# Latent attention in units of a quarter of the queries, with a prologue that starts from the latent

**Trace summary.** The page is one execution under the profiler, slowest core; times in us unless marked ns, Lnnn a source line. Parts: engine busy times, 40 slices in busy tenths (PEclk is TensorE's granted clock), DMA queues, the critical chain, the costliest instruction groups (busy, mean ns, idle before and its releaser), DMA issues.

```text
span 2975.5 us, 39584 instructions
## 1 busy us (share of the span) xinstructions
PE 2732.3 (92%) x14422; PEld 1629.0 (55%) x14423; DVE 1425.3 (48%) x3994; ACT 1096.7 (37%) x2108; POOL 312.3 (10%) x521
## 2 busy tenths in 40 slices
PE   7999988988999989998999989998999989996998
PEld 4566554345656553345656554344656553346997
DVE  3333566653343565643343566643333565644443
ACT  3443323443443422443443423443443423441221
POOL 1000010022000010122000010112000010123111
PEclk9999997998999997988999997988999997987999
DMA  3000000001000000001000000001000000022111
GB/s 94 11 11 1 15 1 1 1 13 40 17 6 1 15 1 1 1 13 40 17 6 1 15 1 1 1 13 40 17 6 1 15 1 1 1 120 85 53 53 39
DMA packets 32411, 56.84 MB, mean 19 GB/s; under 512 B 6980, under 2 KB 23442, under 8 KB 31858
## 3 DMA queue, kind: packets, MB, share of 16 engines
q1 hardware_dynamic: 27490, 41.56, 4.4%
q0 software_dynamic: 4752, 13.02, 1.2%
HBM read 40.24 MB, written 14.32 MB: 18 GB/s over the span
## 4 chain that ended last, share of the span: by engine, by line
PE 81%; DVE 8%; issue 4%; ACT 3%; POOL 1%; another core or an unknown queue 1%; DMA 0%; SPq 0%; DVEq 0%; ACTq 0%; POOLq 0%
PE ps L939 9%; PE ps L1146 9%; PE ps L911 8%; PE ps L884 7%; PE ps L1177 7%; PE ps L1191 5%; PE ps L869 5%; PE ps L929 4%; PE ps L1259 4%; PE ps L1273 4%; PE ps L894 4%; PE ps L1031 3%; PE ps L1049 2%; PE ps L840 1%; PE ps L1060 1%
## 5 line engine op out<-in xcount | busy, mean ns | idle before, releaser
L1146 PE MATMUL ps<-arena 32*128 32x512 f32 (+3 forms) x1536 | 485.9, 610 | 36.6 <-DVE arena L1528 27.5
L1361 DVE TENSOR_REDUCE neg_max<-ps 128x1 f32<-128x128 f32 (+7 forms) x256 | 193.9, 758 | 604.4 <-PE ps L914 549.9
L778 ACT ACTIVATE arena<-ps 128x1024 f32<-128x1024 f32 (+3 forms) x384 | 301.7, 810 | 473.4 <-PE ps L1177 471.4
L1177 PE MATMUL ps<-arena 32*128 32x512 f32 (+3 forms) x1536 | 334.7, 561 | 2.4 <-ACT arena L778 2.4
L911 PE MATMUL ps<-arena 128*128 128x512 f32 (+3 forms) x768 | 305.9, 510 | 25.6 <-ACT arena L700 20.4
L939 PE MATMUL ps<-arena 128*128 128x512 f32 (+3 forms) x768 | 318.0, 501 | 5.6 <-ACT arena L691 1.8
L1146 PEld LDWEIGHTS ps<-arena 32*128 32x128 f32 x1536 | 202.4, 214 | 179.9 <-DVE arena L1528 89.7
L691 ACT ACTIVATE arena<-ps 128x512 f32<-128x512 f32 (+3 forms) x384 | 187.8, 490 | 295.2 <-PE ps L929 293.2
L911 PEld LDWEIGHTS ps<-arena 128*128 128x128 f32 x768 | 144.5, 198 | 164.3 <-issue 131.1
L884 PE MATMUL ps<-turned_t,arena 128*128 128x512 f32 x512 | 229.9, 603 | 1.1 <-ACT turned_t L662 1.1
L1177 PEld LDWEIGHTS ps<-arena 32*128 32x128 f32 x1536 | 144.4, 201 | 152.6 <-ACT arena L778 76.4
(11 more groups left out here) (211 smaller groups left out, 3759.0 us busy)
## 6 DMA issues: line engine op xcount, KB each, us to landing
arena<-in_w_qkv SPq DMA_DIRECT2D x32, 384.0 KB, 3.1
arena<-in_w SPq DMA_DIRECT2D x2, 4096.0 KB, 17.7
xin<-in_x SPq DMA_DIRECT2D x5, 1024.0 KB, 5.5
xres_ids<-sorted_res SPq DMA_DIRECT2D x35, 129.0 KB, 2.2
xin<-sorted_rows SPq DMA_DIRECT2D x35, 128.0 KB
w_out<-in_w_out SPq DMA_DIRECT2D x1, 1024.0 KB
out<-xin,out_row POOLq DMA_INDIRECT x35, 2.8
sorted_res<-xin SPq DMA_DIRECT2D x4, 129.0 KB
```

What stands on the lines that cost most here:

```text
L778: nc.scalar.activation(mprobs_t[n % BUFS][:, 2 * pair:2 * pair + 2, lo:BANK], ps[:, bank:bank + 2, 0:BANK - lo], ACT.Exp).then_inc(mexp_do ...
L1146: nc.tensor.matmul(ps[:, MAX_BANK[m], 0:n], q_heads_t[rows_j, g, t * P:(t + 1) * P], k_heads_t[rows_j, g, c * BANK:c * BANK + n], start=Tr ...
L1177: last = nc.tensor.matmul(ps[:, 3 + j, 0:hi - lo], k_heads_t[rows_j, g, kb * P:(kb + 1) * P], q_heads_t[rows_j, g, lo:hi], start=True, sto ...
L1361: nc.vector.tensor_reduce(neg_max[:, par, t:t + 1], ps[:, buf:buf + 2, :].rearrange("p a n -> p (a n)")[:, 0:n], AX.X, ALU.max, negate=Tru ...
```

**Starting point.**

| | us |
|---|---|
| median of three runs | 2962.06 (2958.49 to 2963.42) |
| profiled execution, its span | 2977.31, 2975.5 |
| TensorE matmul busy | 2732.3 (92%) |
| VectorE, ScalarE, GpSimd busy | 1425.3, 1096.7, 312.3 |
| batch 0: rows normed for the latent attention, first projection on TensorE | 408.62 |
| batch 0: first chunk | 451.3 |
| batch 0: first item | 475.5 |
| batch 0: first turn of the next batch's rows, behind the last item | 643.82 |

**Reference program.**

```python
def mla_attention(x, Wq, Wdkv, Wuk, Wuv, Wo, ln_g, ln_b):   # 16 heads of 16, latent of 128
    q = (x @ Wq.T).reshape(b, t, N_HEADS, HEAD_DIM).transpose(0, 2, 1, 3)
    latent = layernorm(x @ Wdkv.T, ln_g, ln_b)
    k = (latent @ Wuk.T).reshape(b, t, N_HEADS, HEAD_DIM).transpose(0, 2, 1, 3)
    v = (latent @ Wuv.T).reshape(b, t, N_HEADS, HEAD_DIM).transpose(0, 2, 1, 3)
    q = apply_rope(q)      # [x1 * cos - x2 * sin, x1 * sin + x2 * cos]
    k = apply_rope(k)
    scores = jnp.einsum('bhqd,bhkd->bhqk', q, k) / np.sqrt(HEAD_DIM)
    scores = jnp.where(causal, scores, -jnp.inf)
    attn = jax.nn.softmax(scores, axis=-1)
    out = jnp.einsum('bhqk,bhkd->bhqd', attn, v).transpose(0, 2, 1, 3).reshape(b, t, D_MODEL)
    return out @ Wo.T
```

**Patch.** A unit is now a group and a quarter of the queries (256), and the units of one group follow one another: 16 units per batch for 8. An item is two blocks of 128 keys against 256 queries (128 in the second block on the diagonal), 40 items per batch for 48, each with twice as many matmuls of half the width; 320 score matmuls and 320 product matmuls per batch for 192 and 192, with the same columns in all. The causal clearing is one instruction per unit for four. 54 chunks run before the first item, for 38; the rest are still four to an item, now between the two blocks of a pair's scores. In the prologue the latent's projection comes first and its norm is read from PSUM, the copy of the latent by ScalarE is gone, keys and values are projected apart and keys first, rotations take two tiles in one instruction with two buffers, and the first six chunks are issued when half of the keys are turned. ScalarE's copies follow the new banks and order.

```diff
-UNITS = [(0, 0), (1, 0), (0, 1), (1, 1), (2, 1), (3, 1), (2, 0), (3, 0)]
+QUARTER = T // 4
+UNITS = [(g, q) for g in range(NG) for q in range(4)]
 FIRST_CHUNK = [0]
 FIRST_ITEM = [0]
-for _, c_ in UNITS:
-    FIRST_CHUNK.append(FIRST_CHUNK[-1] + GROUP * HALF * (c_ + 1))
-    FIRST_ITEM.append(FIRST_ITEM[-1] + HALF * (c_ + 1))
+for _, q_ in UNITS:
+    FIRST_CHUNK.append(FIRST_CHUNK[-1] + 2 * GROUP * (q_ // 2 + 1))
+    FIRST_ITEM.append(FIRST_ITEM[-1] + q_ + 1)
 CHUNKS, ITEMS = FIRST_CHUNK[-1], FIRST_ITEM[-1]
 MAX_SLOTS = CHUNKS + len(UNITS)
-LEAD, TURN_LEAD, TAKE_LEAD = 6, 3, 4
-ALONE = FIRST_CHUNK[2]
+TURN_LEAD, TAKE_LEAD = 3, 4
+ALONE = FIRST_CHUNK[4]
+ISSUED = ALONE + 6
...
-    (g, c), i = UNITS[u], s - FIRST_CHUNK[u]
-    if c == 0:
-        return g, (i - LEAD + 2) % GROUP, i // GROUP, 0
-    return g, (i - LEAD + 2) % GROUP, HALF + i // (2 * GROUP), (i // GROUP) % 2
+    (g, q), i = UNITS[u], s - FIRST_CHUNK[u]
+    j = (s - ISSUED + 2) % GROUP
+    if q < 2:
+        return g, j, 2 * q + i // GROUP, 0
+    return g, j, 2 * q + i // (2 * GROUP), (i // GROUP) % 2
...
+K_BANK = (0, 1, 6, 7)
 
 
 def chunks_by(n, block):
 
-    return min(ALONE + LEAD + 2 * (2 * n + block + 1), CHUNKS)
+    return min(ISSUED + 2 * (2 * n + block + 1), CHUNKS)
 
 
 def item_of(n):
 
     u = unit_of(FIRST_ITEM, n)
-    return (u, *UNITS[u], n - FIRST_ITEM[u])
+    g, q = UNITS[u]
+    p = n - FIRST_ITEM[u]
+    return u, g, q, p, (P if p == q else QUARTER)
...
-                    c = UNITS[u][1]
-                    for i in range(HALF):
-                        n = FIRST_ITEM[u] + HALF * c + i
-                        pool.wait_ge(mexp_done, b * (2 * ITEMS) + 2 * n + 2)
-                        pool.wait_ge(consts_made, MADE)
-                        nc.gpsimd.affine_select(mprobs_t[n % BUFS][:, :, i * P:(i + 1) * P], mprobs_t[n % BUFS][:, :, i * P:(i + 1) * P],
-                                                [[0, GROUP], [1, P]], ALU.is_ge, 0.0, base=0,
-                                                channel_multiplier=-1).then_inc(mdiag_done, 1)
+                    n = FIRST_ITEM[u + 1] - 1
+                    blocks = mprobs_t[n % BUFS].rearrange("p j (a x) -> p j a x", a=2)[:, :, :, 0:P]
+                    pool.wait_ge(mexp_done, b * (2 * ITEMS) + 2 * n + 2)
+                    pool.wait_ge(consts_made, MADE)
+                    nc.gpsimd.affine_select(blocks, blocks, [[0, GROUP], [0, 2], [1, P]], ALU.is_ge, 0.0, base=0,
+                                            channel_multiplier=-1).then_inc(mdiag_done, 1)
...
                 turn(TURN_LATENT)
-                for t in range(NT):
-
-                    if t % HALF == 0:
-                        turned(TURN_LATENT, t // HALF)
-                    if t >= 4:
-                        pe.wait_ge(mq_taken, b * NT + t - 3)
-                        pe.wait_ge(mlat_taken, b * NT + t - 3)
-                    for kt in range(KT):
-                        last = nc.tensor.matmul(ps[:, t % 4, 0:D + LAT], turned_t[:, kt, t * P:(t + 1) * P], mw_qd[:, kt, :],
-                                                start=(kt == 0), stop=(kt == KT - 1))
+                for n in range(2):
+                    turned(TURN_LATENT, n)
+                    for t in range(4 * n, 4 * n + 4):
+                        for kt in range(KT):
+                            last = nc.tensor.matmul(ps[:, n, (t % 4) * LAT:(t % 4 + 1) * LAT], turned_t[:, kt, t * P:(t + 1) * P],
+                                                    mw_qd[:, kt, D:D + LAT], start=(kt == 0), stop=(kt == KT - 1))
+                    last.then_inc(mlat_done, 1)
+                for i in range(NT // 2):
+                    for t in range(2 * i, 2 * i + 2):
+                        for kt in range(KT):
+                            last = nc.tensor.matmul(ps[:, 2 + i, (t % 2) * D:(t % 2 + 1) * D], turned_t[:, kt, t * P:(t + 1) * P],
+                                                    mw_qd[:, kt, 0:D], start=(kt == 0), stop=(kt == KT - 1))
                     last.then_inc(mq_done, 1)
+                for n in range(2):
+                    for t in range(4):
+                        pe.wait_ge(lat_ready, b * NT + 4 * n + t + 1)
+                        last = nc.tensor.transpose(ps[:, 6 + n, t * P:(t + 1) * P], lat_rows[:, 4 * n + t, :], ident[:])
+                    last.then_inc(lat_turned, 1)
+                for i in range(NT // 2):
+
+                    pe.wait_ge(lat_taken, b * 2 + i // 2 + 1)
+                    for t in range(2 * i, 2 * i + 2):
+                        last = nc.tensor.matmul(ps[:, K_BANK[i], (t % 2) * D:(t % 2 + 1) * D], lat_t[:, t * P:(t + 1) * P],
+                                                mw_kv[:, 0:D], start=True, stop=True)
+                    last.then_inc(mk_done, 1)
...
-                def item_scores(n, pair):
-
-                    u, g, c, kb = item_of(n)
-                    lo = max(kb * P, c * BANK)
-                    hi = (c + 1) * BANK
-                    if kb == 0 and pair == 0:
+                def item_scores(n, pair, first, end):
+
+                    u, g, q, p, more = item_of(n)
+                    if p == 0 and pair == 0:
                         pe.wait_ge(ms_taken, b * MAX_SLOTS + turn_count(u, TAKE_LEAD) + 1)
                     if n >= 1:
                         pe.wait_ge(mexp_done, b * (2 * ITEMS) + 2 * n - 1 + pair)
-                    for j in range(2 * pair, 2 * pair + 2):
-                        rows_j = slice(SLOT * j, SLOT * (j + 1))
-                        last = nc.tensor.matmul(ps[:, 3 + j, 0:hi - lo], k_heads_t[rows_j, g, kb * P:(kb + 1) * P],
-                                                q_heads_t[rows_j, g, lo:hi], start=True, stop=True)
+                    for kb in range(2):
+                        n_q = (QUARTER, more)[kb]
+                        for j in range(2 * pair, 2 * pair + 2):
+                            rows_j = slice(SLOT * j, SLOT * (j + 1))
+                            keys_at = (2 * p + kb) * P
+                            last = nc.tensor.matmul(ps[:, 3 + j, kb * QUARTER:kb * QUARTER + n_q],
+                                                    k_heads_t[rows_j, g, keys_at:keys_at + P],
+                                                    q_heads_t[rows_j, g, (q + 1) * QUARTER - n_q:(q + 1) * QUARTER], start=True, stop=True)
+                        if kb == 0:
+                            chunks(first, end)
                     last.then_inc(mst_done, 1)
...
-                def item_products(n):
-
-                    u, g, c, kb = item_of(n)
-                    lo = max(kb - 4 * c, 0) * P
-                    if kb == 0 and n > 0:
-                        pe.wait_ge(mout_taken, b * (2 * NG) + u)
-                    if kb // 4 == c:
-                        pe.wait_ge(mdiag_done, b * (NG * NT) + HALF * u + kb % 4 + 1)
-                    pe.wait_ge(mexp_done, b * (2 * ITEMS) + 2 * n + 2)
+                def item_products(n, kb):
+
+                    u, g, q, p, more = item_of(n)
+                    if kb == 0:
+                        if p == 0 and n > 0:
+                            pe.wait_ge(mout_taken, b * (NG * 4) + u)
+                        if p == q:
+                            pe.wait_ge(mdiag_done, b * len(UNITS) + u + 1)
+                        pe.wait_ge(mexp_done, b * (2 * ITEMS) + 2 * n + 2)
+                    n_q = (QUARTER, more)[kb]
                     for j in range(GROUP):
-                        last = nc.tensor.matmul(ps[SLOT * j:SLOT * (j + 1), 7, lo:BANK], mv_rows[:, kb, GROUP * g + j, :],
-                                                mprobs_t[n % BUFS][:, j, lo:BANK],
-                                                start=(kb == 0), stop=True, skip_group_check=True)
-                    last.then_inc(mpv_done, 1)
-
-                for use in range(2 * NG):
+                        last = nc.tensor.matmul(ps[SLOT * j:SLOT * (j + 1), 7, QUARTER - n_q:QUARTER],
+                                                mv_rows[:, 2 * p + kb, GROUP * g + j, :],
+                                                mprobs_t[n % BUFS][:, j, kb * QUARTER:kb * QUARTER + n_q],
+                                                start=(p == 0 and kb == 0), stop=True, skip_group_check=True)
+                    if kb == 1:
+                        last.then_inc(mpv_done, 1)
+
+                for use in range(NG):
                     turn_keys(use)
-                pe.wait_ge(mv_taken, b * NT + NT)
-                issued = ALONE + LEAD
-                chunks(0, issued)
+                chunks(0, 6)
+                for use in range(NG, 2 * NG):
+                    turn_keys(use)
+                chunks(6, ISSUED)
                 pe.wait_ge(kt_taken, b * (2 * NG) + 2 * NG)
                 pe.wait_ge(ms_taken, b * MAX_SLOTS + chunk_count(ALONE - 1, TAKE_LEAD) + 1)
+                issued = ISSUED
                 for n in range(ITEMS):
```

(147 more changed lines are left out.)

36 lines of the change are left out of this document (13 added, 23 removed).

**Forecast.** VectorE was taken to bound each batch up to the chunks, TensorE the items; first item 4 us earlier and items 12 us shorter make 16 per batch, 64 off 2962, about 2898. Predicted 2900 us, 8 in 10 between 2850 and 2950.

**Effect.** New time over old: 0.9858, so faster.

The kernel became faster: 2923.02 us (median of nine runs, 2912.26 to 2933.54) where the kernel before took 2962.74 beside it (ten runs, 2954.68 to 2979.25). The ratio is 0.9858, with a 95% interval of 0.9834 to 0.9881, or about 42 us less (40 by the two medians). The gain of 1.4% is clear of the noise. The profiled execution took 2926.56 us, its span is 2924.8.

The account below looks back on a forecast made before the run.

Parts of the forecast that it names:

- The prologue: Start of each batch, paced by VectorE: last rotation near 437 us instead of 447, chunks starting some 12 us earlier.
- A rotation of two tiles: VectorE before the chunks: about 1.9 us in place of 2.6, so 6 us less over eight.
- the norm no longer waits: VectorE before the chunks: the latent's norm no longer waits for a copy or splits the rotations; no size given.
- keys are ready sooner: Before the chunks: the keys are finished earlier than in the kernel before; no size given.
- Sixteen more lone chunks: Before the first item: 16 more chunks run alone, costing about 10 us more on VectorE per batch.
- The forecast's step to the first item: Between the lone chunks and the items: the first item starts about 4 us earlier.
- The items: Stretch paced by TensorE: 156 us per batch, 12 less than 168, with eight items fewer and 16 chunks gone.
- The strongest way to the other side: TensorE in the items: 480 more matmuls at some 40 ns cost 19 us per batch, ending near 2985; slower 0.11.
- the 16 of the other terms: Whole batch: the earlier first item and the shorter items together save 16 us per batch, 64 in four.
- fewer and wider phases: TensorE in the items: sixteen fewer pair phases of about 1 us, and the narrow items are gone.
- Splitting the products: TensorE in the items: twice 256 columns costs 0.15 to 0.2 us more than 512, near 5 us per batch.

**Why the prediction came out high in gain, and what carried the gain.**

The kernel took 2923.02 us where the forecast said 2900 with a range of 2850 to 2950: the direction held, the gain was 42 us (ratio 0.9858) where 62 were forecast. The main cause of the gain is the shorter prologue: with it alone, and units of half of the queries as before, the kernel took 0.9894 of the time before, 31 us less. The units of a quarter bring the other 11 us as the change has them; the two intervals (0.9852 to 0.9936 and 0.9834 to 0.9881) overlap, so these 11 alone are not clear of the noise. With the stall of TensorE removed that comes with the new units, the whole is at 0.9767, or 69 us less, and then the units bring 38.

**The prologue was sized well, and its parts were not.** The forecast had the last rotation at 437 us and the chunks 12 us earlier; it ended at 435.9, and the stretch up to the first chunk fell from 40.9 to 28.1 us per batch. A rotation of two tiles was put at 1.9 us in place of 2.6 and starts every 2.05 us. In batch 0 VectorE's busy time fell by 4.5 us, from 31.2 to 26.7, where the shorter rotations were to save 6. The larger part, 10 us, is time in which VectorE no longer waits: it was idle for 11.5 of 42.7 us, 5.1 of them in one piece before the first projected keys, and is idle for 1.5 of 28.2. The forecast had this only as "the norm no longer waits" and "keys are ready sooner", without a number. Which of the prologue's edits brought how much was not tried.

**Sixteen more lone chunks cost what was forecast.** About 10 us on VectorE were forecast. VectorE's busy time in this stretch grew by 9.5 us, from 17.4 to 26.9, and the stretch by 9.5 too, from 23.9 to 33.4. The forecast's step to the first item does not follow from its own terms: 12 us earlier less 10 is 2, and it wrote 4. Measured, it started 4.9 us earlier in batch 0 and 3.3 as a mean of the four, since the chunks started 12.8 us earlier and their stretch grew by 9.5.

**The items were the term that came short.** The forecast put them 12 us lower per batch; they fell by 8.4, from 174.2 to 165.8. It took 168 us as the time of every batch, which is batch 0, the shortest of the four. Times of the items, with the granted clock over about their first 25 us in brackets:

| | batch 0 | batch 1 | batch 2 | batch 3 |
|---|---|---|---|---|
| kernel before | 168.1 (0.73) | 178.4 (0.50) | 171.9 (0.74) | 178.5 (0.50) |
| the change | 160.6 (0.71) | 166.2 (0.50) | 168.5 (0.50) | 168.0 (0.50) |
| with GpSimd's scales two units later | 162.0 (0.50) | 161.6 (0.50) | 154.0 (0.76) | 155.0 (0.73) |
| with nine more matmuls ahead of the items | 156.9 (0.93) | 155.3 (0.97) | 156.1 (1.00) | 153.4 (0.94) |

Among batches that start at 0.50, the change takes 167.6 us for 178.4, 10.9 less, so the forecast's 12 was near; but more batches start that way than before, three for two.

What the forecast left out is GpSimd's other work: it has no term for it. The scales of the next batch's norm hold GpSimd for 9.7 us. In the kernel before they stood ahead of a unit whose first four items have no diagonal, so the first clearing came four items later. With units of a quarter they stand ahead of the unit (3, 0), whose only item is a diagonal. Its clearing waited until 600.7 us for scales that ended then, TensorE stood still for 3.6 us in each batch, and its clock read 0.66 in the ten us from 600 on. Moving the scales two units later, and nothing else, took the ratio from 0.9858 to 0.9767, or 27 us, more than the 20 by which the forecast missed. Some 23 of the 27 are the stall and the low clock behind it, by the batches that start at 0.50 (167.6 us with the stall, 161.8 without). So two errors partly cancelled, which is luck: without the stall the items would have fallen by more than the 12 that were forecast, by 16.6 among these batches.

**The clock took a share that the forecast did not price.** It counted the lone chunks as VectorE's time only. In the change they run with the granted clock at 0.65 to 0.68, TensorE enters the items at 0.50, and in three of four batches it keeps that for 25 us. The items' time follows the clock, before and after: 168.1 us at 0.96 and 178.4 at 0.89 before, 160.6 at 0.92 and 168.5 at 0.87 after. With nine more matmuls of 512 columns among the lone chunks the clock there was 0.82 to 0.90, the items fell by 10.4 us per batch and the kernel by 27 us, to a ratio of 0.9768. The Trainium skill, "TensorE: Matmul & The Clock Gate", Part 1, says that the throttled state is the default and that activity releases it; by that, matmuls nobody reads can pay, and this run agrees with its 27 us. The lone chunks show a limit to it: from 448 us to 484 a matmul was in flight for over 35 of 36 us, and the clock stayed at 0.50.

**The strongest way to the other side did not happen.** It was that each of the 480 further matmul instructions per batch costs some 40 ns that streaming does not hide, 19 us per batch. No row stood behind the 40 ns, and its end near 2985 does not follow: 19 us less the 16 of the other terms is 3 per batch, or 2974. With the stall removed, 1578 matmul instructions went through the items in 161.6 us at a clock of 0.90; with the old units and the same prologue 1098 took 176.4 us at 0.90. So 480 instructions more went with 14.8 us less. Half of that, 7.4 us, is the sixteen chunks that left the items (169.0 us at 0.90 with the old units and 54 chunks ahead); the other half comes with the new units and items. That it is owed to fewer and wider phases, as the forecast argued, was not tried by itself.

**Splitting the products costs somewhat more than was forecast.** Three product phases of 256 columns with nothing between them take 1.50 us in the last unit, one alone 0.64:

```profile
627.05 0.64 PE L1205 MATMUL ps<-arena,mv_rows 128*32 128x256 f32 x8
628.47 1.50 PE L1205 MATMUL ps<-arena,mv_rows 128*32 128x256 f32 x24
```

Each further phase is 0.43 us, so breaking one off alone costs 0.64 - 0.43 = 0.21. The Trainium skill, "TensorEngine Tiling (Array Packing)", Key Properties, says that changing the tiling mode drains TensorE; scores use 32 rows and products 32 columns, and these rows agree, though they would look the same if a phase had an end of 0.21 us that only another phase behind it hides. A batch has 80 product phases for 48, so an estimate from these rows is 32 x 0.21 = 6.7 us per batch, where near 5 were forecast. It did not eat the gain.

What stays open: what makes the clock come back early in one batch and late in another. It moves from batch to batch in every kernel here, so some 4 of the 27 us that moving GpSimd's scales brought may be chance.

**What to carry to other kernels.**

When the grain of the work is changed, go through every engine's queue and ask what side work was placed by the old grain: a number such as "ahead of unit 12" keeps its meaning only if the slack behind that unit is the same, and here one such number was worth 27 of 69 us. Price the idle time that an edit removes as well as the work: here it was the larger part of the prologue's gain. Compare stretches bound by TensorE at equal granted clock before you say what an edit did to them. And a stretch in which TensorE waits for another engine can have a second price in the stretch behind it, where the clock is still low, as here; nine matmuls put there lengthened their stretch by 4.4 us and shortened the next by 10.4.

**What the runs showed of the hardware.**

TensorE's granted clock fell from 1.00 to 0.50 around three us in which a matmul was in flight for 1.68, and stayed there while matmuls were in flight nearly all the time. Windows of the kernel after, batch 0, around the fall and the return:

```profile
442.00:445.00 3.00, 2.80 (x17) 1.54 (x18) 3.00 (x14) 0.00 (x0) 0.00 (x0) 1.00 0.00 0
445.00:448.00 3.00, 1.68 (x13) 0.80 (x10) 3.00 (x11) 0.00 (x0) 0.00 (x0) 0.85 0.00 0
448.00:451.00 3.00, 3.00 (x13) 1.52 (x10) 2.13 (x9) 0.00 (x0) 0.00 (x0) 0.50 0.02 5
...
481.00:484.00 3.00, 3.00 (x21) 1.70 (x21) 1.97 (x6) 1.83 (x2) 0.00 (x0) 0.50 0.02 5
484.00:487.00 3.00, 3.00 (x29) 1.36 (x26) 1.84 (x3) 1.08 (x2) 1.00 (x1) 0.90 0.00 0
```

From 448 to 484 us a matmul is in flight for over 35 of 36 us, and the clock stays at 0.50 all the same. The chunks use 32 of 128 rows each, and at half clock the same few matmuls fill more time; which of the two holds the clock down no run here tells apart. Here, at least, time in flight was no sign of a high clock.
